# Two small VectorE steps change places in the edge sweep of a graph network

### Which function is being tuned?

```python
edge_dst, edge_src = edge_index[0], edge_index[1]
pre = irrep_linear(x, W_pre0, b_pre0, W_pre1)
p0, p1 = split_irreps(pre)
ip1 = jnp.einsum('eum,eum->eu', p1[edge_dst], p1[edge_src]) / 3.0
s0 = jnp.concatenate([p0[edge_dst], p0[edge_dst], ip1], axis=-1)
...
w = ssp(edge_attr @ W_f1) @ W_f2 * (ssp(s0 @ W_s1) @ W_s2)      # ssp: softplus - log 2
w1, w2, w3, w4 = jnp.split(w, 4, axis=-1)
x0e, x1e = split_irreps(x[edge_src])
out0 = w1 * x0e * sh0[:, None] + w4 * (jnp.einsum('eum,em->eu', x1e, sh1) / jnp.sqrt(3.0))
out1 = w2[:, :, None] * x0e[:, :, None] * sh1[:, None, :] + w3[:, :, None] * x1e * sh0[:, None, None]
out = jax.ops.segment_sum(merge_irreps(out0, out1), edge_dst, num_segments=N)
```

### What was edited?

In VectorE's list of the second sweep, `turned_one_hot` and `accumulate` stand ahead of `softplus` instead of behind it. No step is added, removed or altered.

```diff
-                pipelined(v, (3, one_hot), (3, weights), (4, accumulate_first), (4, target), (3, messages), (2, softplus), (0, turned_one_hot), (4, accumulate),
+                pipelined(v, (3, one_hot), (3, weights), (4, accumulate_first), (4, target), (3, messages), (0, turned_one_hot), (4, accumulate), (2, softplus),
                           (1, products), ring=U)
```

### Where does the old version spend its time?

The page is one execution under the profiler, slowest core; times in us unless marked ns, Lnnn a source line. Parts: engine busy times, 40 slices in busy tenths (PEclk is TensorE's granted clock), DMA queues, the critical chain, the costliest instruction groups (busy, mean ns, idle before and its releaser), DMA issues. The chain is left out here.

```text
span 1146.1 us, 22684 instructions
## 1 busy us (share of the span) xinstructions
PE 928.5 (81%) x5515; PEld 602.7 (53%) x5516; DVE 870.5 (76%) x2261; ACT 473.9 (41%) x1431; POOL 735.5 (64%) x776
## 2 busy tenths in 40 slices
PE   3656688519999998687599999999999999999863
PEld 1123233105455554476366666666666666666643
DVE  6765544317777777784499899998999999999867
ACT  2343434203233332275344545545455454555520
POOL 3777777757777776000577777777777777777710
PEclk9676989859999999799699999999999999999996
DMA  9545566647777777012887788888888788888602
GB/s 337 218 193 199 219 238 240 236 142 216 215 213 213 213 214 200 3 65 91 264 256 240 244 244 242 249 238 239 248 236 245 236 252 243 240 242 247 191 1 92
DMA packets 130321, 239.33 MB, mean 209 GB/s; under 512 B 58069, under 2 KB 70907, under 8 KB 130141
## 3 DMA queue, kind: packets, MB, share of 16 engines
q0 software_dynamic: 39840, 164.07, 42.8%
q1 hardware_dynamic: 90044, 74.39, 23.0%
q10 hardware_dynamic: 384, 0.28, 0.1%
HBM read 184.55 MB, written 54.12 MB: 208 GB/s over the span
## 5 line engine op out<-in xcount | busy, mean ns | idle before, releaser
L889 PE MATMUL ps<-ring,aw 128*128 128x512 f32 x332 | 186.6, 650 | 19.4 <-DVE aw L837 14.0
L1251 POOL DMA_INDIRECT ring<-tab_d,ed x166 | 160.6, 967 | 64.8 <-issue 27.6
L806 POOL DMA_INDIRECT ring<-xt_d,ed x166 | 157.8, 950 | 59.6 <-issue 38.7
L484 POOL DMA_INDIRECT slots_d<-stage,stage_pos x157 | 156.9, 999 | 47.9 <-issue 46.3
L1293 PE MATMUL ps<-oh,mm_sb 128*128 128x128 f32 x1328 | 184.0, 281 | 4.5 <-DVE acc L1421 4.5
L1261 POOL TENSOR_TENSOR dot<-ring,ed 128x768 f32<-128x768 f32 x83 | 122.0, 1470 | 92.3 <-issue 71.2
L1293 PEld LDWEIGHTS ps<-oh,mm_sb 128*128 128x128 f32 x1328 | 161.0, 191 | 20.7 <-issue 13.7
L1347 ACT ACTIVATE ohs<-oh,ed 128x128 f32<-128x128 f32 x498 | 161.4, 388 | 2.1 <-DVE oh L1444 2.1
L1295 PE MATMUL ps<-ohs,mm_sb 128*128 128x384 f32 x332 | 134.6, 487 | 0.0
L598 PE MATMUL ps<-wf,x 32*128 32x512 f32 x320 | 69.8, 820 | 59.1 <-ACT stage L526 45.0
L1355 ACT ACTIVATE ipT<-ps 128x256 f32<-128x256 f32 x83 | 31.8, 383 | 192.6 <-PE ps L1278 192.6
(11 more groups left out here) (235 smaller groups left out, 1756.3 us busy)
## 6 DMA issues: line engine op xcount, KB each, us to landing
ef<-slots_d SPq DMA_DIRECT2D x83, 512.0 KB, 4.4
ilb<-f_d SPq DMA_DIRECT2D x83, 128.0 KB, 3.8
tab_d<-tabrow SPq DMA_DIRECT2D x5, 896.0 KB, 3.6
ed<-slots_d SPq DMA_DIRECT2D x166, 8.0 KB, 3.3
ring<-xt_d,ed POOLq DMA_INDIRECT x166, 3.8
ring<-tab_d,ed POOLq DMA_INDIRECT x166, 4.8
xt_d<-x SPq DMA_DIRECT2D x10, 257.0 KB, 3.2
out<-outrow SPq DMA_DIRECT2D x5, 512.0 KB, 2.8
```

What stands on the lines that cost most here:

```text
L484: g.indirect_dma_start(slots_d[:, :], bass.IndirectOffsetOnAxis(ap=stage_pos[:, q, k:k + 1], axis=0), stage[:, q, k, :], None).then_inc(sc ...
L806: gp.indirect_dma_start(xg[:, c, k, :], None, xt_d[:, :], bass.IndirectOffsetOnAxis(ap=ed[:, c, k, JD:JD + 1].bitcast(I32), axis=0))\
L889: pe.matmul(ps[:, 2 * u, :], aw[:, r, k, :], xg[:, c, k, 0:D], start=(alone or k == 0), stop=(alone or k == 1))
L1251: gp.indirect_dma_start(xj[:, r, k, :], None, tab_d[:, :], bass.IndirectOffsetOnAxis(ap=ed[:, c, k, JD:JD + 1].bitcast(I32), axis=0))\
```

### How long did it take before?

| what | value |
|---|---|
| median of 3 runs | 1145.2 us (1144.97 to 1147.05) |
| the profiled execution, its own time | 1147.83 us |
| its span in the profile | 1146.1 us |
| TensorE busy, over the span | 928.5 us (81%) |
| VectorE busy, over the span | 870.5 us (76%) |
| GpSimd busy, over the span | 735.5 us (64%) |
| TensorE / VectorE busy in 100 us of the second sweep (800 to 900) | 93.39 / 90.71 us |
| granted TensorE clock there | 1.00 |
| `products` on VectorE, times in the span | 83 |

### What did the forecast say?

The prediction took a loop through TensorE and VectorE to set each turn of the second sweep; 0.21 us over 83 groups, taken as 16.5 us, added to 1145.2 gave about 1162 us, range 1156 to 1168 us.

### Faster or slower?

The kernel now needs 1.5% more time.

The changed kernel takes 1163.4 us (median of 4 runs, 1160.57 to 1168.23), the kernel before 1145.53 us (4 runs): 17.9 us more, a ratio of 1.0146 with a 95% interval of 1.0117 to 1.0174.

The account below looks back on a forecast made before the run.

Parts of the forecast that it names:

- Which loop sets the turn: Second sweep: the end of TensorE's `sums(1)` releases VectorE's `accumulate`, `products` follows 906.20 to 906.80, and `inner` waits for it.
- The wait that goes away: VectorE's 0.41 us wait ahead of `softplus`, 27.3 us over 64 turns, lies beside the loop and only changes its name.
- The slot, not the duration: `softplus` between `accumulate` and `products` takes 0.21 us to the next start, moving `products` from 906.80 to near 907.0.
- The late factors on TensorE: `factors` must wait for the later `softplus` but fits into TensorE's stretch before `inner`; nothing was added for it.
- The sum: Second sweep: 83 groups x 0.21 us = 17 us, a little less for first and last turns, taken as 16.5.
- The counter-case: VectorE's total, not `sums(1)`, sets `accumulate`: up to 27 us back, half about 1132 us; chance of over 0.2% faster 0.05.

### Why was the prediction right?

The main cause of the 17.9 us is the place of the softplus: it moved from a stretch in which VectorE had to wait anyway into the one stretch of the turn in which every tenth of a microsecond counts, between the accumulation and the products. A turn of the sweep went from 6.50 to 6.70 us, and the sweep from 535.6 to 550.4 us between the first and the last products step. TensorE's stretch in the loop stayed (4.73 us before, 4.74 us after); what grew is the way from the accumulation to the products, from 0.60 to 0.81 us.

- Which loop sets the turn: the prediction took it to run from VectorE's products through TensorE's turning, sums and hidden matmuls back to the accumulation and the products. Right. With a blank step (an instruction of the softplus's form and size whose result nobody reads) put between accumulation and products, and the softplus left early, turns took the same 6.70 us. With softplus and turned one-hot both put there they took 6.97 us, and the kernel 1186.73 us against 1148.99 us. With the blank put ahead of the accumulation they stayed at 6.49 to 6.53 us.
- The wait that goes away is worth nothing: right. With the turned one-hot alone moved ahead, the softplus's wait for the logarithm fell from 27.3 us to 2.2 us, 31.8 us appeared ahead of the accumulation in its place, and the time was the same (ratio 1.0001, 0.9988 to 1.0014).
- The slot, not the duration, is the price: the softplus takes 0.28 us, but the next instruction starts 0.20 us after it. The prediction took 0.21 us from the spacing of two starts; turns grew by 0.20 us in the loop and by 0.14 us in the fourteen common turns written out ahead of it and behind it (6.55 to 6.69).
- The late factors on TensorE cost nothing more: right, though the room, for which the prediction worked out no number, was nearly used up. They now wait 0.40 us for the softplus, and in most turns TensorE still stands 0.15 us idle until the products are done, where it was 0.42 us. With the softplus behind the products that room was gone, and a turn took 7.34 us.
- The sum: 83 x 0.21 = 17 us, rounded down to 16.5, was a little too large for the sweep, which lost 14.8 us, because written-out turns lost 0.14 us and turns of mixed groups nothing. That the time came out at 1163.4 us, so close to the 1162 us, is in part luck. Of the 20.4 us between the two profiled spans 15.4 are the change's: 14.8 in the sweep and 0.6 in the last turns behind it, where the softplus now stands behind the accumulation too. Another 3.3 us lie ahead of the sweep, in code that the change does not touch, and 2.0 us behind it, where TensorE ran part of the time at the lower clock (granted 0.77 over 14.7 us). The norm behind it was 0.3 us shorter. Whether the moved steps make that drop of the clock likelier is not shown: with a blank step ahead of the accumulation and the softplus left early it was 0.78 over 15.2 us, and with both steps behind the accumulation it was 1.00. The kernel before, run again beside the experiments, took 1148.99 and 1150.22 us (13 runs each), so 17.9 us is no sharper a figure than to some 3 to 5 us.
- The counter-case, that VectorE's total sets the accumulation and the removed wait comes back as time: it does not hold for the common turns, where VectorE stood 0.86 us ahead of the accumulation after the change. For the turns of mixed groups its premise holds: there a blank step cost 0.2 us in either place, while the exchange of two steps cost nothing (8.11 against 8.12 us).

### What carries over to other kernels?

A wait on a busy engine is worth something only if its end lies in the loop that sets the turn; to see that, follow which semaphore releases the instruction behind it, here the sums for the accumulation. On an engine that works through its list in order, put work that nothing in the loop waits for in front of the step that waits for another engine, and nothing between that step and the one that releases the other engine. To price a place in such a list without touching dependencies, put a blank step there and read the length of a turn: the same step cost 0.20 us in one place and almost nothing in the place before it.

### What was not expected of the hardware?

Two profiles of one kernel differed by 6.5 us in span, and the second sweep began as much later (first products at 552.8 and 559.3 us), while the common turns in the sweep agreed to 0.01 us. Over all eight profiles of this case the first products start between 552.8 and 560.0 us, with the same steps ahead of them. For a change inside the sweep the length of a turn is the sharper measure.
